# Attention scores from two float32r parts, two heads at a time in the halves of the array

## The diff under test

Queries and keys are split in two float32r parts, a high part (written by ScalarE) and the rest (written by VectorE); the third part and its steps on ScalarE and GpSimd are gone. Three products of parts (high by high, low by high, high by low) of 16 rows each, with the three rows of the maximum between them, make 51 rows. A pair of heads shares the stack: the first head's 51 rows begin at row 0, the second's at row 64, and the two heads' products are issued one after the other, each into a PSUM bank of its own. The rows of the maximum are zero in the query stack until the maxima are known, so the products for the maxima take all 51 rows. The chunks for the maxima have 402 keys. There are 32 pairs of maximum products a unit, spread by the table PAIRS, and the first five pairs of a unit are done one unit earlier still. `turn_max` runs twice a unit instead of three times. TensorE's 16 units are written out with constant addresses, while ScalarE and VectorE keep their loops. The stacks are stored as four-byte words, and the memory of the key and query stacks is still shared with the experts' arrays.

```diff
@@ -77,24 +79,22 @@
     TOP = N * 2 // E
     SB = TOP // P
     EPS = 1e-5
-    MAXROW = 96
-    ROWS = MAXROW + 3
-
-    QPART = [0, 0, 0, 1, 1, 2]
-    KPART = [0, 1, 2, 0, 1, 0]
-
-
-    ITEMS = [(2, 1, 2, 0, 2), (1, 0, 1, 2, 0), (1, 1, 1, 1, 1), (1, 1, 1, 1, 1), (1, 1, 1, 1, 1), (1, 1, 1, 1, 1), (1, 1, 1, 1, 0), (2, 1, 1, 1, 0), (2, 1, 1, 1, 1), (1, 1, 1, 1, 1), (1, 1, 1, 1, 0), (1, 2, 1, 1, 1), (1, 1, 1, 0, 0)]
-    assert sum(map(sum, ITEMS)) == 64
-
-
-    ROUNDS = [(0, 2), (2, 1), (3, 1)]
-    ROUND_OF = [0, 0, 1, 2]
-    NR = len(ROUNDS)
+
+    HALF = 64
+    MAXROW = 32
+    ROWS = 51
+    QROWS = [(0, 0), (16, 1), (35, 0)]
+    KROWS = [(0, 0), (16, 0), (35, 1)]
+
+
+
+    EARLY = 5
+    PAIRS = [(1, 1), (1, 1), (1, 2), (1, 1), (1, 2), (1, 1), (1, 2), (1, 1), (1, 2), (1, 1), (1, 2), (1, 2), (1, 1)]
+    LATE_KT = 11
+    assert sum(map(sum, PAIRS)) == 32 and sum(map(sum, PAIRS[LATE_KT:])) == EARLY
+    NR = 2
 
     def bank_of(n):
-
-
         return ((0, 1, 2, 1)[n] if n < 4 else (n - 4) % 3), {3: 2, 4: 4, 5: 2, 6: 4}.get(n, 3)
...
@@ -103,10 +103,11 @@
     def rows(kt):
         return P if kt < KT - 1 else LAST
 
-    q_scr = nc.dram_tensor("q_parts_scratch", [3, C, N], BF16, kind="Internal").ap()
-    k_scr = nc.dram_tensor("k_parts_scratch", [2, 3, C, M], BF16, kind="Internal").ap()
-    ones_scr = nc.dram_tensor("ones_scratch", [2, P, P], BF16, kind="Internal").ap()
-    assert H * M <= 2 * P * P
+    q_scr = nc.dram_tensor("q_parts_scratch", [2, C, N], F32, kind="Internal").ap()
+    k_scr = nc.dram_tensor("k_parts_scratch", [2, 2, C, M], F32, kind="Internal").ap()
+    CONST = -(-NP * M // P)
+    const_scr = nc.dram_tensor("ones_and_zeros_scratch", [2, P, CONST], F32, kind="Internal").ap()
+    assert NP * 512 <= P * CONST
     xn_scr = nc.dram_tensor("normed_tokens_scratch", [N, C], F32, kind="Internal").ap()
...
@@ -128,11 +129,15 @@
         probs = big[:, :].rearrange("p (s j q) -> p s j q", s=2, j=4)
         xn = big[:, :].rearrange("p (t c) -> p t c", t=NT)
         ctok = big[:, 0:KT * CK].rearrange("p (t c) -> p t c", t=KT)
-        Ks = sb("key_stack", [P, H * M], BF16)
-        ks = Ks[:, :].rearrange("p (h m) -> p h m", h=H)
-
-        kparts = ks[:, H // 2:, :].rearrange("p h m -> p (h m)")[:, 0:NC * 3 * M].rearrange("p (c s m) -> p c s m", c=NC, s=3)
-        Qs = sb("query_stack", [P, 2 * H * 512], BF16)
+
+        kaddr = nc.sbuf_base
+        Kmem = sb("expert_arena", [P, NP * M])
+        Ks = nc.alloc_sbuf_tensor_at("key_stack", [P, NP * M], F32R, offset=kaddr)
+        ks = Ks[:, :].rearrange("p (h m) -> p h m", h=NP)
+        kparts = Ks[:, NP // 2 * M:].rearrange("p (c s m) -> p c s m", c=NC, s=2)
+        qaddr = nc.sbuf_base
+        Qmem = sb("token_arena", [P, 2 * NP * 512])
+        Qs = nc.alloc_sbuf_tensor_at("query_stack", [P, 2 * NP * 512], F32R, offset=qaddr)
         vs = sb("values_and_ones", [P, KT, H, 32])
         cT = sb("context_T", [P, 2, M])
...
@@ -368,26 +369,30 @@
             load_kv(sp, wkv[1], C, L1_xattn_Wv, L1_xattn_bv, C, s_w)
             sp.wait_ge(s_const, 2)
             for n in range(2):
-                sp.dma_start(ones_scr[n], onesb[:, :]).then_inc(s_ones, 16)
+                sp.dma_start(const_scr[n], consts[:, n, :]).then_inc(s_ones, 16)
 
             def store_k(layer, c):
 
-                sp.wait_ge(s_kparts, len(KB) * (NC * layer + c + 1))
+                sp.wait_ge(s_kt, len(KB) * (NC * layer + c + 1))
                 sp.dma_start(k_scr[layer, :, c * P:(c + 1) * P, :].rearrange("s p m -> p s m"),
-                             kparts[:, c, :, :]).then_inc(s_kst[c], 16)
+                             kparts[:, c, :, :].bitcast(F32)).then_inc(s_kst[c], 16)
 
             def stack_k(layer, c):
 
                 sp.wait_ge(s_kst[c], 16 * (layer + 1))
-                for b, part in enumerate(KPART):
-                    sp.dma_start(ks[HD * b:HD * (b + 1), c * H // 2:(c + 1) * H // 2, :],
-                                 k_scr[layer, part, c * P:(c + 1) * P, :].rearrange("(h d) m -> d h m", d=HD)).then_inc(s_kstack[c], 16)
+                for i in range(2):
+                    for row, part in KROWS:
+                        r0 = HALF * i + row
+                        sp.dma_start(ks[r0:r0 + HD, c * NP // 2:(c + 1) * NP // 2, :].bitcast(F32),
+                                     k_scr[layer, part, c * P:(c + 1) * P, :].rearrange("(h i d) m -> i d h m", i=2, d=HD)[i]).then_inc(s_kstack[c], 16)
 
             def ones_k():
 
                 sp.wait_ge(s_ones, 32)
-                sp.dma_start(ks[MAXROW:ROWS, :, :].rearrange("p h m -> p (h m)"),
-                             ones_scr.rearrange("n p q -> (n p q)")[0:H * M].partition_broadcast(3)).then_inc(s_krows, 16)
+                for i in range(2):
+                    r0 = HALF * i + MAXROW
+                    sp.dma_start(Ks[r0:r0 + 3, :].bitcast(F32),
+                                 const_scr[0].rearrange("p q -> (p q)")[0:NP * M].partition_broadcast(3)).then_inc(s_krows, 16)
...
@@ -401,14 +406,21 @@
 
             def stack_q(qb):
 
-                wait(s_qparts, qparts.next(NC))
-                for part in range(3):
+                wait(s_qt, qparts.next(NC))
+                for part in range(2):
                     sp.dma_start(q_scr[part, :, bass.ds(qb * 512, 512)].rearrange("(c p) q -> p c q", p=P),
-                                 parts[:, part, :, :]).then_inc(s_qst, 16)
-                wait(s_qst, qst.next(48))
-                for b, part in enumerate(QPART):
-                    sp.dma_start(Qs[HD * b:HD * (b + 1), bass.ds((qb & 1) * (H * 512), H * 512)].rearrange("p (h q) -> p h q", h=H),
-                                 q_scr[part, :, bass.ds(qb * 512, 512)].rearrange("(h d) q -> d h q", d=HD)).then_inc(s_qstack, 16)
+                                 parts[:, part, :, :].bitcast(F32)).then_inc(s_qst, 16)
+                place = (qb & 1) * (NP * 512)
+                for i in range(2):
+                    r0 = HALF * i + MAXROW
+                    sp.dma_start(Qs[r0:r0 + 3, bass.ds(place, NP * 512)].bitcast(F32),
+                                 const_scr[1].rearrange("p q -> (p q)")[0:NP * 512].partition_broadcast(3)).then_inc(s_qstack, 16)
+                wait(s_qst, qst.next(32))
+                for i in range(2):
+                    for row, part in QROWS:
+                        r0 = HALF * i + row
+                        sp.dma_start(Qs[r0:r0 + HD, bass.ds(place, NP * 512)].bitcast(F32).rearrange("p (h q) -> p h q", h=NP),
...
@@ -656,15 +643,16 @@
 
             def max_item(qb, g, n):
 
-                j, t, chunk = n // 16, n // 4 % 4, n % 4
-                h = 4 * g + j
+                r, t, chunk, i = n // 32, n // 8 % 4, n // 2 % 4, n % 2
+                pair = 2 * g + r
                 bank, ago = bank_of(n)
                 mx_free.next()
-                if mx_free.turn is not None or mx_free.n > ago:
+                if mx_free.n > ago:
                     pe.wait_ge(s_mx, mx_free.now() - ago)
-                q0 = (qb & 1) * (H * 512) + h * 512 + t * P
+                r0 = HALF * i
+                q0 = ((qb & 1) * NP + pair) * 512 + t * P
                 m0 = MSTART[chunk]
-                ins = pe.matmul(ps[:, bank, 0:MC], Qs[0:MAXROW, bass.ds(q0, P)], ks[0:MAXROW, h, m0:m0 + MC],
+                ins = pe.matmul(ps[:, bank, 0:MC], Qs[r0:r0 + ROWS, q0:q0 + P], ks[r0:r0 + ROWS, pair, m0:m0 + MC],
                                 start=True, stop=True)
                 ins.then_inc(s_mxmm, 1)
 
@@ -673,25 +661,26 @@
             def turn_max(r):
                 take_misc()
                 pe.wait_ge(s_mp, mp_seen.next())
-                rowsT = ps[MAXROW:ROWS, MISC, :].bitcast(BF16)
-                for n in range(4 * ROUNDS[r][1]):
-                    ins = pe.transpose(rowsT[:, n * P:(n + 1) * P], mparts[:, r, n, :], identb[:, :])
+                for i in range(2):
+                    r0 = HALF * i + MAXROW
+                    for t in range(4):
+                        ins = pe.transpose(ps[r0:r0 + 3, MISC, :].bitcast(BF16)[:, t * P:(t + 1) * P], mparts[:, r, 4 * i + t, :], identb[:, :])
                 ins.then_inc(s_mT, 1)
-                mrow_seen.next(ROUNDS[r][1] - 1)
+                mrow_seen.next(1)
                 leave_misc(s_mrow, mrow_seen)
 
             sc_free = Count()
 
             def score(qb, g, kt, j):
                 r = rows(kt)
-                h = 4 * g + j
+                pair, r0 = 2 * g + j // 2, HALF * (j % 2)
                 bank, ago = bank_of(4 * kt + j)
                 sc_free.next()
-                if sc_free.turn is not None or sc_free.n > ago:
+                if sc_free.n > ago:
                     pe.wait_ge(s_exp, sc_free.now() - ago)
-                pe.matmul(ps[0:r, SCB + bank, :], ks[0:ROWS, h, kt * P:kt * P + r],
-                          Qs[0:ROWS, bass.ds((qb & 1) * (H * 512) + h * 512, 512)],
```

(236 more changed lines are left out.)

104 lines of the change are left out of this document (31 added, 73 removed).

## The computation

```python
def _xattn(query, ctx):                       # query: layer-normed x
    q = (query @ Wq + bq).reshape(B, Nq, 16, 16).transpose(0, 2, 1, 3)
    k = (ctx @ Wk + bk).reshape(B, Nk, 16, 16).transpose(0, 2, 1, 3)
    v = (ctx @ Wv + bv).reshape(B, Nk, 16, 16).transpose(0, 2, 1, 3)
    attn = softmax(einsum('bhqd,bhkd->bhqk', q, k) * 16 ** -0.5, axis=-1)
    out = einsum('bhqk,bhkd->bhqd', attn, v)
    return out.transpose(0, 2, 1, 3).reshape(B, Nq, 256) @ Wo + bo

x = x + L0_xattn(layernorm(x), ctx)
x = x + L0_ffn(layernorm(x))                  # top-1 experts with a capacity of 100
x = x + L1_xattn(layernorm(x), ctx)
x = x + L1_ffn(layernorm(x))                  # each of 8 experts takes its 512 best tokens
```

## The kernel as it stood

| | |
|---|---|
| time, median of 3 runs | 1920.6 us (1920.12 to 1921.44) |
| span of the profiled execution | 1921.9 us |
| PE busy | 1738.1 us, 90% |
| PEld busy | 728.3 us, 38% |
| DVE busy | 1295.1 us, 67% |
| ACT busy | 1098.1 us, 57% |
| POOL busy | 246.9 us, 13% |
| share of the chain that ended last | PE 85%, DMA 6%, DVE 3%, ACT 3% |

### Profiler output for the unedited kernel

One profiled execution on the slowest core, in us unless ns is written; L12 is line 12 of the kernel. 1 busy time (PEld: TensorE's weight loads), 2 busy tenths in 40 slices (PEclk: granted clock), 3 DMA queues, 4 the chain that ended last, 5 costly groups with the idle time before them and its releaser, 6 DMA issues.

```text
span 1921.9 us, 32629 instructions
## 1 busy us (share of the span) xinstructions
PE 1738.1 (90%) x9388; PEld 728.3 (38%) x9388; DVE 1295.1 (67%) x2879; ACT 1098.1 (57%) x2058; POOL 246.9 (13%) x641
## 2 busy tenths in 40 slices
PE   6599999999999999846999999999999995399997
PEld 4323333333333332423333333333333323266765
DVE  5388886888688885435888868887888844612211
ACT  4147775777677777412477767776777782022221
POOL 3031000100010000100310001001000000124332
PEclk8579998999999999966799989999999997599999
DMA  8900300300030000373012003000300005025341
GB/s 181 138 1 17 34 2 3 50 2 1 3 50 1 1 1 1 61 108 49 1 27 24 2 3 51 2 1 19 34 2 2 1 1 197 22 66 128 75 126 22
DMA packets 52880, 72.58 MB, mean 38 GB/s; under 512 B 4106, under 2 KB 44689, under 8 KB 52562
## 3 DMA queue, kind: packets, MB, share of 16 engines
q1 hardware_dynamic: 46552, 61.90, 17.0%
q0 software_dynamic: 6144, 8.39, 2.5%
HBM read 50.62 MB, written 19.66 MB: 37 GB/s over the span
## 4 chain that ended last, share of the span: by engine, by line
PE 85%; DMA 6%; DVE 3%; ACT 3%; issue 2%; POOL 1%; SPq 1%; ACTq 0%; POOLq 0%; DVEq 0%
PE ps L708 22%; PE ps L667 22%; PE ps L692 20%; PE ps L970 6%; PE ps L989 6%; PE ps L678 2%; PE ps L733 2%; PE ps L650 2%; DMA query_stack<-q_parts_scratch 1%; DMA w_out<-in_L_xattn_Wo_dram 1%; DMA k_parts_scratch<-key_stack 1%; DMA q_parts_scratch<-parts 1%; ACT probs_or_tokens L1075 1%; PE ps L619 1%; PE ps L718 1%
## 5 line engine op out<-in xcount | busy, mean ns | idle before, releaser
L1274 DVE TENSOR_REDUCE max_of_chunks<-ps 128x1 f32<-128x401 f32 x2048 | 1047.3, 568 | 261.9 <-PE ps L667 251.2
L1075 ACT ACTIVATE probs_or_tokens<-ps 128x512 f32<-128x512 f32 (+1 forms) x1664 | 881.2, 598 | 327.3 <-PE ps L692 315.9
L667 PE MATMUL ps<-key_stack,query_stack 96*128 96x401 bf16 x2048 | 679.5, 353 | 31.4 <-DMA query_stack<-q_parts_scratch 30.0
L692 PE MATMUL ps<-query_stack,key_stack 99*128 (+2 forms) x1664 | 616.7, 386 | 24.2 <-issue 11.0
L708 PE MATMUL ps<-probs_or_tokens,values_and_ones 128*32 128x512 f32 (+1 forms) x3328 | 452.9, 612 | 2.7 <-ACT probs_or_tokens L1075 1.4
L667 PEld LDWEIGHTS ps<-key_stack,query_stack 96*128 (+1 forms) x2048 | 199.6, 99 | 552.2 <-DVE max_of_chunks L1274 308.4
L692 PEld LDWEIGHTS ps<-query_stack,key_stack 99*128 99x128 bf16 (+1 forms) x1664 | 164.4, 100 | 207.3 <-ACT probs_or_tokens L1075 50.8
L515 POOL TENSOR_TENSOR max_parts<-zero_column,max_work 128x4 bf16<-128x4 f32 (+1 forms) x96 | 19.9, 208 | 1041.7 <-DVE max_work L1279 1041.7
L970 PE MATMUL ps<-query_stack,key_stack 128*128 128x512 f32 x256 | 115.8, 607 | 0.7 <-ACT query_stack L1185 0.7
L989 PE MATMUL ps<-key_stack 128*128 128x256 f32 x512 | 113.5, 380 | 0.0
L708 PEld LDWEIGHTS ps<-probs_or_tokens,values_and_ones 128*32 128x32 f32 (+1 forms) x3328 | 66.1, 108 | 122.2 <-issue 67.3
(11 more groups left out here) (164 smaller groups left out, 907.5 us busy)
## 6 DMA issues: line engine op xcount, KB each, us to landing
key_stack<-in_L_ffn_W_dram SPq DMA_DIRECT2D x16, 1024.0 KB, 9.6
query_stack<-q_parts_scratch SPq DMA_DIRECT2D x48, 256.0 KB, 9.4
key_stack<-k_parts_scratch SPq DMA_DIRECT2D x24, 400.2 KB, 13.6
q_parts_scratch<-parts SPq DMA_DIRECT2D x24, 256.0 KB, 2.4
k_parts_scratch<-key_stack SPq DMA_DIRECT2D x4, 1200.8 KB, 10.4
x_resident<-in_x_dram SPq DMA_DIRECT2D x1, 2048.0 KB, 10.6
normed_tokens_scratch<-probs_or_tokens SPq DMA_DIRECT2D x4, 512.0 KB, 9.3
out_dram<-x_resident SPq DMA_DIRECT2D x1, 2048.0 KB, 11.8
```

Source lines behind the costliest of these rows:

```text
L667: ins = pe.matmul(ps[:, bank, 0:MC], Qs[0:MAXROW, bass.ds(q0, P)], ks[0:MAXROW, h, m0:m0 + MC], start=True, stop=True)
L692: pe.matmul(ps[0:r, SCB + bank, :], ks[0:ROWS, h, kt * P:kt * P + r], Qs[0:ROWS, bass.ds((qb & 1) * (H * 512) + h * 512, 512)], start=True ...
L1075: act.activation(probs[0:r, par, j, :], ps[0:r, SCB + bank_of(4 * kt + j)[0], :], ACT.Exp, scale=SCALE).then_inc(s_exp, 1)
L1274: dve.tensor_reduce(mpart[:, r, (n - first) // 4, n % 4:n % 4 + 1], ps[:, bank_of(n)[0], 0:MC], AX.X, ALU.max).then_inc(s_mx, 1)
```

## On the chip

The changed kernel takes 2389.3 us (median of 5 runs, 2359.5 to 2418.5) where the kernel before takes 1920.6. The runs differ by the clock that TensorE was granted (mean 0.77 in the run of 2359.5 us, 0.74 in that of 2418.5), and the profiled execution is the longest of them.

The account below looks back on a forecast made before the run. The prediction took TensorE as the attention's bound before and VectorE after, at 37 us a unit: 5.2 us less in each of 30 units, 156 us, so 1920 - 156, near 1765 us, between 1690 and 1860.

Parts of the forecast that it names:

- The products fall by half: In an attention step on TensorE, paired half-array products halve the 9 x 0.2 us, saving about 11 us a unit.
- Two passes or a load that the other half does not hide: float32r products in attention lengthen a step by some 0.2 us, 2.6 us a unit; about 2000 us; chance of slower 0.16.
- Then VectorE sets the pace, 37 us a unit: In attention, VectorE's work near 35 us a unit plus about 2 us of mutual waits, against TensorE's some 31.
- A smaller risk is the clock: TensorE's clock might fall, as it stood at 0.50 where VectorE paced TensorE; no time was given to it.
- The earlier wait for the key stack about cancels: Fewer splitting steps and the now earlier wait for the whole key stack offset each other, for about no net time.

## Review

### Why the prediction was wrong

The prediction was 1765 us, within 1690 to 1860. The kernel took 2389.3 us and moved the other way.

**What made the kernel slower.** The largest part is TensorE's clock: in the attention of the profiled run it stood at half, 1.2 GHz, for 54% of the time, where the kernel before had 3%. The score and maximum products now take 51 rows of the array instead of 99 and 96. With the changed order kept and the products in single file, taking them over 128 rows gave 2198.5 us at a mean clock of 0.93, and taking them over 51 rows 2992.5 us at 0.61. The same holds in bfloat16 and the old order: cut to 51 rows, the old kernel with its TensorE program unrolled went from 1905.8 us to 2076.2 us in the shortest of four runs. So fewer rows alone can bring the half clock. In the changed kernel itself, where two 51-row products run side by side, the waits have a part too: with VectorE's reductions halved in width and nothing else changed, the clock was 0.79 and 0.82 in two runs, against 0.74 to 0.77 in five. How much of its half clock is due to rows and how much to waits was not separated.

Of the 495 us between the two profiled spans the clock makes about 270, an estimate from the steps at either level. The other parts are about 170 us of longer steps at full clock and 57 us of later starts. The profiled run is the slowest of five; if the 59 us that the fastest one is shorter by are all clock, its clock part is some 210 us, still the largest. Without the half clock the changed kernel would still be slower, by an estimated 225 us, the other two parts.

The Trainium skill ("TensorE: Matmul & The Clock Gate", Part 1, "What's actually happening") says that the gate on the clock goes by how busy TensorE has been recently. With busy as the profile counts it, the traces here do not agree with that as it stands: with 51 rows in single file, units with TensorE busy for 99 to 100% of 73 to 76 us stayed at 0.50, and with 128 rows a unit with it busy for 93% of 46 us stayed at 1.00.

**"The products fall by half": right.** The prediction took it that a float32r product streams as fast as a bfloat16 one and that two halves overlap. They do, as the windowed timeline of the changed kernel shows at full clock (start, us, what; L682 is the score product, L655 the maximum product):

```profile
526.30 0.51 PE L682 MATMUL ps<-query_stack,key_stack 51*128 51x512 f32 x2
526.64 0.34 PE L655 MATMUL ps<-key_stack,query_stack 51*128 51x402 f32 x2
526.83 0.39 PE L682 MATMUL ps<-query_stack,key_stack 51*128 51x512 f32 x1
```

Two score products and two maximum products take 0.53 us until the next product starts, where single file took 2 x 0.22 + 2 x 0.17 = 0.78 us. The two of a pair start 3 to 6 ns apart in the trace. The Trainium skill ("TensorE: Matmul & The Clock Gate", Part 3, "Measured speedup vs the span model") counts about 4 ns for each further product that runs in its own part of the array, and the trace agrees. Two passes or a load that the other half does not hide, the way in which the prediction saw the time end above 1920 us (at some 2000), did not show while products followed each other.

**"Then VectorE sets the pace, 37 us a unit": wrong, the first failed step.** The prediction took VectorE's 35 us of work in a unit and added 2 us for waits of the engines on each other. That was far too little: at full clock a step takes 3.59 us, 47 us for 13 steps, longer than the 3.15 us of before, although the paired products take TensorE less time. The chain of waits of the changed kernel at full clock shows a stretch of it (L1212 is VectorE's maximum, L1039 ScalarE's exponential):

```profile
509.86 0.23 PE ps L655
510.09 0.58 DVE max_of_chunks L1212
510.67 0.04 issue
510.71 0.45 PE ps L655
...
513.13 0.47 PE ps L682 x2
513.60 0.59 ACT probs_or_tokens L1039
514.19 0.04 issue
514.24 0.45 PE ps L682
```

TensorE waits for a reduction to free a bank, then its product takes 0.45 us from the start of its weight load, and then it waits for an exponential: the engines work in turn, not side by side. Back to back, a product follows in 0.17 to 0.23 us, so each such wait also exposes a load and a filling of the array. In single file over 128 rows, in the same order and at full clock, a step took 3.73 us: the overlap of the halves was worth about 0.1 us a step, where the prediction had 0.9. Issuing the maximum products singly brought a step to 3.49 us, reductions of half the width to 3.30 us. So the waits for VectorE carry a good part and the pairing a small one; how much of the remainder belongs to ScalarE, to the loads after each wait or to the order was not separated.

**"A smaller risk is the clock": wrong, the second failed step.** The sum gave the clock nothing, and the clock cost about 270 us. The prediction tied the risk to VectorE setting TensorE's pace, by a row of the kernel before with a clock of 0.50 in which VectorE was busy for 7.41 of 8 us; in that row TensorE was itself busy for 7.83 of them. A TensorE that idles was not needed: with 51 rows in single file it was busy for 99% of a unit at half clock, and with 128 rows in the same order, idle for 7% of a unit, it never left full clock in the attention. Useless products of 128 rows by 512 columns, added where a bank was free, made the kernel faster (2299.1 us, at a clock of 0.84 in the profiled run), so the clock was worth more than the work.

**"The earlier wait for the key stack about cancels" with the fewer splitting steps: wrong, a smaller step.** The first maximum product began at 106.2 us instead of 71.8, since the broadcast of the rows of ones, 30.6 us on the chain of waits, now lies in front of it; the first weighing came 45 us later, and 12 us more were lost at the second layer.

**The unrolled program,** TensorE's units written out with constant addresses, had no price in the prediction. By itself it made the old kernel faster: 1905.8 us, a ratio of 0.992 (0.991 to 0.994).

### What to carry to other kernels

Before two half-array products are put side by side, look at what the rows of the array do to the granted clock: a change that fills fewer rows can slow everything on TensorE, the untouched products too (the mean of a weighing product went from 612 to 815 ns), and a PE row of nines at a clock of 5 tenths is the sign of it. A shorter product brings nothing where TensorE then waits in its order for banks that two other engines free one at a time; price the round trip (here 0.04 us, then 0.45 us to the next result) and not only the busy times. To tell a clock effect from a wait, compare the same stretch of work at both levels in one trace, then change only the rows.

### What the runs showed of the hardware

- In single file the level of the clock followed the rows that the products took: 51 rows gave a mean of 0.61 over the run, 128 rows with zeros in 26 of them 0.93, in the same instruction order. Half clock with 51 rows lasted through whole units of 65 to 76 us in which TensorE was busy for 95% or more.
- With the same 51 rows and pairs, shorter reductions on VectorE gave a mean clock of 0.79 and 0.82 in two runs, against 0.74 to 0.77 in five runs without them.
- A pair of 51-row float32r products of 402 columns took 0.18 to 0.23 us at full clock when it followed another pair, little more than one bfloat16 product of 96 rows (0.17 us); after a wait, a product took 0.45 us with its load.
- Products in rows 0 to 50 and 64 to 114 started 3 to 6 ns apart and ran side by side, each into a bank of its own.
